# Reordering the last layer of a four-layer graph network, with its second mean squares on ScalarE

### Which function is being tuned?

```python
def _layernorm(x): ...                       # over the last axis, eps 1e-5, no gain or bias
x = _layernorm(x + L0(x, adj, ...))          # two graph convolutions, then four LSTMs over windows
x = _layernorm(x + L1(x, adj, ...))          # two residual graph convolutions:
#   h = relu(h @ w_loop + adj @ (h @ w_neigh) + b), twice, then (x + h) / 2
x = _layernorm(x + L2(x, adj, ...))          # A_hat @ x, W1, batch-norm, relu, W2, batch-norm
x = _layernorm(x + L3(x, adj, W, a))
def L3(h, adj, W, a):
    Wh = h @ W
    e = (Wh @ a1)[:, :, None] + (Wh @ a2)[:, None, :]
    e = where(e >= 0, e, 0.2 * e)
    e = where(adj == 0, -inf, e)
    return softmax(e, -1) @ Wh
```

### What was edited?

It has five parts. (1) In the trail's neighbour product, each of the two banks is split and handed on by itself. (2) The inputs of the last layer are loaded during the third layer's last block, into the space of the adjacency's high part, and ScalarE's exponential table is loaded there. (3) The second batch-norm's parameters are computed at the head of the last layer's block. (4) The mean over the features is taken out of W3 once, so that the sum that the final layer-norm sees has no mean; its mean squares are eight ScalarE squares with a sum along the row for each batch, instead of VectorE statistics, and the scaling has no shift. (5) The order of the last layer is written out call by call for all eight batches; the first batches use other PSUM banks, and in the last batch VectorE takes three of the eight masks and half of the output scaling, and the store goes in two halves.

```diff
-        def node_major(bank, features, w, first=True):
+        def node_major(bank, features, w, first=True, nodes=range(NT)):
...
+                done(nc.vector.tensor_reduce(wm[:, :], STG[:, :], AX_X, ALU.add))
+                done(nc.vector.tensor_scalar(wm[:, :], wm[:, :], 1.0 / D, None, ALU.mult))
+                done(nc.vector.tensor_scalar(W3[:, 0:D], STG[:, :], wm[:, 0:1], None, ALU.subtract))
...
         def pe_trail_neigh(pe, l, layer):
             at.reach(pe, l, (1, 3)[layer])
-            node_major(PT, F1, M[:, 3 + 2 * layer, :]).then_inc(pt.sem, 1)
+            node_major(PT, F1, M[:, 3 + 2 * layer, :], nodes=range(4)).then_inc(first_pe.sem, 1)
+            node_major(PT, F1, M[:, 3 + 2 * layer, :], nodes=range(4, NT)).then_inc(pt.sem, 1)
...
             if u == 3:
                 if l:
+                    first_pe.reach(act, l, 1)
+                    nc.scalar.activation(flat(N1h[:, 0:4, :]), PS[:, PT, :], ACT.Copy).then_inc(first_hi.sem, 1)
                     pt.reach(act, l, 3)
-                    nc.scalar.activation(flat(N1h[:, :, :]), bank2(PT), ACT.Copy).then_inc(at.sem, 1)
+                    nc.scalar.activation(flat(N1h[:, 4:NT, :]), PS[:, PT + 1, :], ACT.Copy).then_inc(at.sem, 1)
...
+                    first_hi.reach(dve, l, 1)
+                    dve_low(flat(N1l[:, 0:4, :]), PS[:, PT, :], flat(N1h[:, 0:4, :])).then_inc(first_lo.sem, 1)
                     at.reach(dve, l, 2)
-                    dve_low(flat(N1l[:, :, :]), bank2(PT), flat(N1h[:, :, :])).then_inc(dt_.sem, 1)
+                    dve_low(flat(N1l[:, 4:NT, :]), PS[:, PT + 1, :], flat(N1h[:, 4:NT, :])).then_inc(dt_.sem, 1)
...
                     sp.dma_start(NAT2[n % 2][:, :], adj[n * P:(n + 1) * P, :]).then_inc(nat_in[n % 2], 16)
+                    if n >= 2:
+                        xa_in.reach(sp, n - 3)
+                        sp.dma_start(flat(XA[:, n - 2]), x1_dram[n - 2]).then_inc(xa_in.sem, 16)
...
+                nc.scalar.preload_act_table(ACT.Exp)
...
-        with nc.Block() as block:
-            batch_norm_params(block, [(2, flat(S2[:, :, :]), C_G2, C_BE2)], 10, 2)
...
+        FRONT_BANKS = [(PB, PB + 1), (0, 1)] + [(PF, PF)] * (B - 2)
+        LAST = B - 1
+        LAST_ON_DVE = (3, 5, 7)
...
+                def row_squares(b):
+                    sum_ok.reach(act, b)
+                    out_ok.reach(act, b - 2)
+                    opow.reach(act, b - 2)
+                    for t in range(NT):
+                        ins = nc.scalar.activation(XO[b % 2][:, t, :], XR[b % NR][:, t, :], ACT.Square, scale=1.0 / math.sqrt(D),
+                                                   accum_out=OV3[:, b % 2, t:t + 1])
+                    ins.then_inc(ovar.sem, 1)
...
-                for i in range(-5, B):
-                    maximum(i + 2, 0)
-                    added(i + 4, 1)
-                    maximum(i + 2, 1)
-                    score(i + 1, 2)
...
-                    front_stats(i + 4)
-                    out_stats(i)
-                    score(i + 2, 0)
-                    added(i + 5, 0)
-                    score(i + 2, 1)
+                batch_norm_dve(dve, BN2, 10, 2)
...
+                added(0, 0)
+                added(0, 1)
+                added(1, 0)
+                front_stats(0)
+                added(1, 1)
+                added(2, 0)
+                front_stats(1)
...
+                score(7, 6)
+                score(7, 7)
+                mask(7, 3)
+                mask(7, 5)
+                mask(7, 7)
+                totals(7)
+                mixed(7)
+                out_scale(7, 1)
```

More of the change, by code:

```diff
@@ L1375, in _, with batch_norm_pool @@
+        def batch_norm_pool(pool, groups, base_dve, base_pool):
+            for k, (r, _, _, _) in enumerate(groups):
+                pool.wait_ge(bn_dve, base_dve + 2 * k + 2)
+                nc.gpsimd.tensor_tensor(bnp[:, r, 2:3], bnp[:, r, 5:6], neg_half[:, 0:1], ALU.pow).then_inc(bn_pool, 1)
+        BN1 = [(0, flat(S1[:, 0]), C_G1, C_BE1), (1, flat(S1[:, 1]), C_G1 + 1, C_BE1 + 1)]
+        BN2 = [(2, flat(S2[:, :, :]), C_G2, C_BE2)]
+        with nc.Block() as block:
             @block.vector
@@ new lines, in _ @@
+                features(0, 0)
+                front_scale(1, 1)
+                row_terms(0)
+                features_taken(0)
+                features(1, 0)
+                features(1, 1)
+                slopes(0, 0)
+                front_scale(2, 0)
+                normal(4)
+                taken(1)
+                features(2, 0)
+                front_scale(2, 1)
+                slopes(0, 1)
+                slopes(1, 0)
+                slopes(1, 1)
+                normal(5)
+                exponential(0, 0)
@@ new lines, in _ @@
+                exponential(0, 1)
+                features(2, 1)
+                exponential(0, 2)
+                front_scale(3, 0)
+                taken(2)
+                exponential(0, 3)
+                normal(6)
+                exponential(0, 4)
+                exponential(0, 5)
+                exponential(0, 6)
+                slopes(2, 0)
+                front_scale(3, 1)
+                slopes(2, 1)
+                features(3, 0)
+                front_scale(4, 0)
+                exponential(0, 7)
@@ new lines, in _ @@
+                features(3, 1)
+                front_scale(4, 1)
+                features(4, 0)
+                exponential(1, 0)
+                features(4, 1)
+                taken(3)
+                exponential(1, 1)
+                squares(0)
+                exponential(1, 2)
+                exponential(1, 3)
+                normal(7)
+                exponential(1, 4)
+                row_squares(0)
+                exponential(1, 5)
+                exponential(1, 6)
+                out_scale(0, 0)
@@ new lines, in _ @@
+                exponential(1, 7)
+                slopes(3, 0)
+                front_scale(5, 0)
+                exponential(2, 0)
+                front_scale(5, 1)
+                slopes(3, 1)
+                exponential(2, 1)
+                taken(4)
+                exponential(2, 2)
+                out_scale(0, 1)
+                exponential(2, 3)
+                exponential(2, 4)
+                row_squares(1)
+                slopes(4, 0)
+                features(5, 0)
+                exponential(2, 5)
@@ new lines, in _ @@
+                exponential(2, 6)
+                features(5, 1)
+                exponential(2, 7)
+                front_scale(6, 0)
+                slopes(4, 1)
+                front_scale(6, 1)
+                taken(5)
+                exponential(3, 0)
+                features(6, 0)
+                exponential(3, 1)
+                features(6, 1)
+                squares(1)
+                exponential(3, 2)
+                squares(2)
+                row_squares(2)
+                exponential(3, 3)
@@ new lines, in _ @@
+                exponential(3, 4)
+                slopes(5, 0)
+                front_scale(7, 0)
+                exponential(3, 5)
+                slopes(5, 1)
+                out_scale(1, 0)
+                exponential(3, 6)
+                out_scale(1, 1)
+                exponential(3, 7)
+                front_scale(7, 1)
+                taken(6)
+                exponential(4, 0)
+                exponential(4, 1)
+                squares(3)
+                slopes(6, 0)
+                exponential(4, 2)
@@ new lines, in _ @@
+                slopes(6, 1)
+                features(7, 0)
+                exponential(4, 3)
+                features(7, 1)
+                exponential(4, 4)
+                exponential(4, 5)
+                out_scale(2, 0)
+                exponential(4, 6)
+                exponential(4, 7)
+                exponential(5, 0)
+                out_scale(2, 1)
+                row_squares(3)
+                taken(7)
+                exponential(5, 1)
+                exponential(5, 2)
+                exponential(5, 3)
@@ new lines, in _ @@
+                squares(4)
+                exponential(5, 4)
+                row_squares(4)
+                exponential(5, 5)
+                out_scale(3, 0)
+                exponential(5, 6)
+                exponential(5, 7)
+                exponential(6, 0)
+                out_scale(3, 1)
+                slopes(7, 0)
+                exponential(6, 1)
+                exponential(6, 2)
+                slopes(7, 1)
+                squares(5)
+                exponential(6, 3)
+                exponential(6, 4)
@@ new lines, in _ @@
+                exponential(6, 5)
+                exponential(6, 6)
+                exponential(6, 7)
+                row_squares(5)
+                exponential(7, 0)
+                exponential(7, 1)
+                out_scale(4, 0)
+                out_scale(4, 1)
+                exponential(7, 2)
+                exponential(7, 3)
+                exponential(7, 4)
+                exponential(7, 5)
```

(354 more changed lines are left out.)

616 lines of the change are left out of this document (319 added, 297 removed).

### Where does the old version spend its time?

The page is one execution under the profiler, slowest core; times in us unless marked ns, Lnnn a source line. Parts: engine busy times, 40 slices in busy tenths (PEclk is TensorE's granted clock), DMA queues, the critical chain, the costliest instruction groups (busy, mean ns, idle before and its releaser), DMA issues. The chain is left out here.

```text
span 1217.7 us, 16321 instructions
## 1 busy us (share of the span) xinstructions
PE 1084.5 (89%) x5930; PEld 920.6 (76%) x5930; DVE 729.1 (60%) x1600; ACT 528.4 (43%) x914; POOL 361.8 (30%) x328
## 2 busy tenths in 40 slices
PE   5897899999999999999999979989996568888875
PEld 5676778878878878878878768877883248888875
DVE  6634654564564564564563654634645669999993
ACT  3376343343343343343343433332337156666755
POOL 1100101031031031031030030200716438788985
PEclk9999899999999999999999989999998778889897
DMA  8010000010010010010020000010103320000002
GB/s 262 1 35 1 18 1 1 18 34 0 17 34 0 17 34 0 17 34 0 17 69 0 17 35 18 1 35 18 52 1 103 105 69 1 1 9 28 19 18 70
DMA packets 34684, 36.91 MB, mean 30 GB/s; under 512 B 1309, under 2 KB 29002, under 8 KB 34634
## 3 DMA queue, kind: packets, MB, share of 16 engines
q1 hardware_dynamic: 34512, 36.25, 9.4%
q10 hardware_dynamic: 90, 0.02, 0.0%
q0 software_dynamic: 32, 0.00, 0.0%
HBM read 27.88 MB, written 8.39 MB: 30 GB/s over the span
## 5 line engine op out<-in xcount | busy, mean ns | idle before, releaser
L789 ACT ACTIVATE gate<-PS,cols 128x256 f32<-128x256 f32 (+2 forms) x312 | 155.8, 566 | 208.0 <-PE PS L94 196.7
L1842 PE MATMUL PS<-wh,v 128*128 128x129 f32 x1024 | 137.0, 299 | 14.6 <-DVE xr L1761 11.5
L1842 PEld LDWEIGHTS PS<-wh,v 128*128 128x128 f32 x1024 | 134.0, 215 | 16.0 <-ACT v L1601 13.4
L1685 POOL TENSOR_TENSOR v<-v,PENT 128x1024 f32<-128x1024 f32 x64 | 135.3, 2134 | 19.5 <-DVE v L1744 19.5
L92 PE MATMUL PS<-XSh,WIh 128*128 128x256 f32 (+2 forms) x312 | 116.8, 374 | 16.9 <-DVE XSl L834 7.5
L844 DVE TENSOR_TENSOR IG<-gate 128x256 f32<-128x256 f32 (+2 forms) x48 | 24.0, 499 | 172.5 <-ACT gate L789 172.5
L92 PE MATMUL PS<-ATh,N0h 128*128 128x512 f32 x320 | 126.9, 397 | 0.0
L592 POOL TENSOR_SCALAR VE<-MV 128x8 f32<-128x8 f32 x16 | 6.9, 433 | 400.7 <-DVE MV L534 400.7
L93 PE MATMUL PS<-ATl,N0h 128*128 128x512 f32 x320 | 125.2, 391 | 0.0
L94 PE MATMUL PS<-ATh,N0l 128*128 128x512 f32 x320 | 124.9, 390 | 0.0
L92 PE MATMUL PS<-ATh,N1h 128*128 128x512 f32 x256 | 106.4, 416 | 7.9 <-DVE N1l L871 7.9
(11 more groups left out here) (251 smaller groups left out, 2370.9 us busy)
## 6 DMA issues: line engine op xcount, KB each, us to landing
NAT<-in_adj_dram SPq DMA_DIRECT2D x8, 512.0 KB, 8.5
XL<-in_x_dram SPq DMA_DIRECT2D x8, 512.0 KB, 4.4
x_dram<-Z SPq DMA_DIRECT2D x8, 512.0 KB, 3.0
XA<-x_dram SPq DMA_DIRECT2D x8, 512.0 KB, 3.2
out_dram<-xo SPq DMA_DIRECT2D x8, 512.0 KB, 3.2
XN<-in_x_dram SPq DMA_DIRECT2D x7, 512.0 KB, 3.7
XL<-x_dram SPq DMA_DIRECT2D x4, 512.0 KB, 4.2
Z<-x_dram SPq DMA_DIRECT2D x4, 512.0 KB, 3.9
```

The source lines that it names most:

```text
L789: nc.scalar.activation(gates[g][:, 0:n], PS[:, g, 0:n], ACT.Tanh if g == GATE_G else ACT.Sigmoid, bias=col(C_LSTM + 4 * (p - 1) + g)).then ...
L1685: nc.gpsimd.tensor_tensor(V[j][:, :], V[j][:, :], PENT[:, j, :], ALU.add).then_inc(m_ok.sem, 1)
L1842: mm = nc.tensor.matmul(att(t), V[j][:, t * P:(t + 1) * P], WH[b % NW][:, j, :], start=(j == 0 and t % 3 == 0), stop=(j == NT - 1), skip_g ...
```

### What were the times without the change?

| | |
|---|---|
| time, median of 3 runs | 1219.44 us (1218.46 to 1219.93) |
| the profiled execution | 1219.49 us, span 1217.7 us |
| PE / DVE / ACT / POOL busy | 1084.5 / 729.1 / 528.4 / 361.8 us |
| time slices 33 to 40 of 40 (the last layer is in them), DVE | 6 9 9 9 9 9 9 3 tenths |
| chain that ended last, share of the span | DVE 9%, PE 8%, issue 2%, ACT 1%, POOL 1% |

### Faster or slower?

The edit saved 2.8% of the run time.

The changed kernel takes 1184.45 us, median of 4 runs (1182.49 to 1186.90), against 1219.31 us before: a ratio of 0.9716, with a 95% interval of 0.9696 to 0.9735, or 34.9 us less. The profiled execution took 1182.49 us with a span of 1180.7 us, 37.0 us shorter than the span before.

A forecast was written before the change was run, and what follows sets the result against it. The prediction took VectorE to bound the last layer and summed 9 + 12 + 6 + 4 = 31 us, less 1 us for loads: 1219.4 - 30 = 1189 us, with 1174 to 1206 in 8 of 10 cases.

The forecast's parts named there:

- VectorE sets the pace of the last layer: Last layer, 985 to 1204 us: VectorE was taken as the pacing engine, busy 199.80 of 219 us, against TensorE's 185.03.
- the 16 us counted: Second layer-norm's statistics removed from VectorE in the last layer: about 18 us, of which 16 counted because neighbours overlap.
- 9 us net for the steady part: Last layer's steady part: about 9 us gained, from 16 us of VectorE statistics removed and about 7 us added.
- the 7 us of added work: Added to VectorE in the last layer: three masks, half of one batch's scalings in front and half behind, one copy.
- 12 us at the start: Start of the last layer: 12 of 28 us gained by shared block, earlier loads and table, and four batches filling waits.
- 6 us for three masks less on GpSimd in the last batch: End of the last layer: three of eight GpSimd masks, 2134 ns each, move to VectorE, gaining 6 us.
- The split scalings and stores and the longer squares: End of the last layer: split scalings and stores give 2 us, longer squares take 2 to 3 us back.
- 4 us for the split neighbour product: Fused layers: TensorE waits 7.9 us for the low part of the neighbour product; halving it should give 4 us.
- 1 us lost by the earlier loads: Last layer's input loads now share the queue with the adjacency loads, costing 1 us.
- 37 us of squares on ScalarE: Last layer: 64 added squares with sum reads take ScalarE 37 us, which fit its 80 idle us.
- the way to a slower kernel through them: In-order ScalarE queue puts squares ahead of exponentials TensorE needs, ending at about 1226 us; slower was given 0.06.

### Why was the prediction right, and where its terms were off?

The forecast was 1189 us, in a range of 1174 to 1206, and the kernel took 1184.45 us, 34.9 us less than before where 30 were forecast. The main cause is in the last layer: VectorE has less to do there, and the new order lets that count. From the first to the last batch's totals the layer takes 150.4 us instead of 171.2; 16.1 us of that are work that VectorE no longer has, and 4.7 us are idle time of VectorE that went. The side cause is the split of the neighbour product in the fused layers, 10.3 us. The direction and the engine that sets the pace were right. That the sum came so near is in part luck: terms that were off went both ways.

**VectorE sets the pace of the last layer, and the moved statistics are its gain: right, but half of the reason.** With the statistics back on VectorE in the new order the kernel took 1198.8 us, 14.4 us more, close to the 16 us counted. But the same move alone, in the old order, took 1214.8 us, a gain of 4.6 us, and leaving the statistics out there altogether gave 1210.8 us. The stretch from the first batch's mix with the residual to the last's shows why. The rows are the kernel before, the old order without statistics, the new order with the statistics on VectorE, and the changed kernel; columns: us in all; busy us of PE, PEld, DVE, ACT and POOL with their instructions; clock; DMA share and GB/s.

```profile
1033.72:1203.75 170.03, 147.90 (x1164) 144.37 (x1164) 154.67 (x393) 110.95 (x185) 144.02 (x139) 0.90 0.06 17
1034.65:1198.94 164.29, 143.49 (x1164) 139.51 (x1164) 139.75 (x280) 106.70 (x184) 140.95 (x125) 0.93 0.06 18
1022.42:1186.26 163.84, 139.36 (x1144) 136.21 (x1144) 152.21 (x357) 100.67 (x176) 132.78 (x113) 0.95 0.07 20
1019.25:1168.57 149.32, 133.96 (x1144) 131.25 (x1144) 138.65 (x244) 115.61 (x286) 133.67 (x113) 0.98 0.06 19
```

In the old order 14.9 us less work on VectorE made the stretch only 5.7 us shorter; its idle time grew from 15.4 to 24.5 us. In the new order 13.6 us less work made it 14.5 us shorter, with 11.6 and 10.7 us of idle time. A busy share of 137.00 in 140.8 us had made VectorE look like the only limit. Beside it ran a ring through TensorE, mix, sums, linear product, transposes, scores, mix, which the fixed order of the two engines closed: its first two turns take 26.97 and 27.13 us with the statistics and without them. Some 3 us of such a turn, by the pace of the matmuls behind, are TensorE's clock, which fell to 0.50 after its own waits in the ring. The new order issues a batch's transposes, maxima and scores further ahead, and VectorE's wait for the transposes in the last layer shows the ring open, first the kernel before, then the changed kernel (us in all, times, longest):

```profile
DVE v L1744 <- PE PS L125: 7.3, 5, 2.6
DVE VT L2029 <- PE PS L125: 2.5, 2, 1.4
```

How much of the gain is the clock's alone, no run shows. In the last four of the seven turns the changed kernel's chain runs mostly through TensorE's sums (16.17 us of the last turn's 18.8), so there TensorE sets the pace more than VectorE.

Apart from the squares and from the split, all the rest of the change brought 10.2 us (1219.3 - 1198.8, less the split's 10.3), the squares alone 4.6, and both together 24.6 (1219.3 - 1194.7): nearly 10 us come only from having both. How the 10.2 us divide among the order, the earlier loads and the shared block was not tried.

**9 us net for the steady part (16 us less of statistics, 7 us more of masks, scalings and a copy): too small.** It gave 20.8 us. What failed is the 7 us of added work: the front half of a batch's scaling, the copy and the last scaling lie outside this stretch, and the three masks fall into its last part, behind the last row maximum, where VectorE had been idle for 11.5 of 30.4 us. So the 16 us came whole (16.1 measured). The 4.7 us of idle time that the order took away were no term of the sum.

**12 us at the start: too large.** From the second batch-norm to the first totals, 6.3 us went. The first maximum comes 4.0 us sooner after the batch-norm (23.4 against 27.4 us). Of these, 1.8 us lie ahead of the first batch's batch-norm output (3.9 to 2.1 us, with the 1.3 us load of ScalarE's table gone from there) and 2.2 us in the chain from there to that maximum: batch-norm output, transpose, add, statistics, power, scale, transpose, linear product, transpose. One batch still needs 20.2 of its 22.4 us for it; work on other batches fills its waits, but does not make it much shorter.

**6 us for three masks less on GpSimd in the last batch: too large.** With all eight on GpSimd the kernel took 1187.2 us, 2.8 us more, within the overlap of the runs. TensorE's last 128 matmuls run 16.17 us without a pause either way, behind the mix of the batch before; what was counted was the length of the masks, not the wait that ends last. The split scalings and stores and the longer squares were to cancel, and did: behind the last totals it is 14.1 us before and 14.0 us with all masks on GpSimd, by one profile of each.

**4 us for the split neighbour product: too small.** With the product whole again the kernel took 1194.7 us, 10.3 us more. TensorE's waits for the low part fell from 7.9 us in seven pieces to one of 1.7 us, not by half: it can start after a copy of 0.58 us and a low part of 0.68 us for half of the product, instead of 1.01 and 1.22 us for the whole. In the fused layers TensorE's idle time fell by 6.5 us in all (32.3 to 25.8) and its busy time by 2.4 us; some of the latter is a fall of the clock that did not come, told below.

**1 us lost by the earlier loads: 2.6 us.** The block they share grew from 39.0 to 41.6 us; GpSimd's waits on the adjacency loads there came to 7.2 us in five pieces, 6.3 and 0.9 us for the two buffers, against one of 5.1 us. The loads were not tried alone.

**37 us of squares on ScalarE, and the way to a slower kernel through them: the work was mis-sized, and the path not taken.** Eight squares with their sums take 2.45 us, some 20 us for all 64, since the read of a sum (190 ns) overlaps the next square. Without any squares the kernel took 1182.9 us, 1.6 us less.

### What carries over to other kernels?

An engine that is busy 97% of a stretch, as VectorE was here, need not be the only thing that holds it: follow the chain of work around one turn of the pipeline, and see whether a ring through another engine's fixed order takes the same time. Taking work away gives its full length only where no such ring stands beside it, and a new order gives its full gain only when the work fits in it, so the two are measured together and apart. Look at the clock in such a ring too: here waits of 0.8 to 1.6 us on TensorE were followed by sums at half the clock, about 3 us of a turn of 27. At the end of a kernel, ask which engine runs without a pause into the last result; work taken off any other bought little here (2.8 us where 6 were counted).

### What was not expected of the hardware?

Masks on VectorE and on GpSimd hold each other up. In the changed kernel's last batch VectorE's three masks, with both operands in SBUF, took 1219 to 3157 ns each, and GpSimd's three at that time 7.30 us, while six of them took 12.59 us with VectorE's masks gone, 2.1 us each. GpSimd's masks beside VectorE's scores, which read one operand from PSUM, kept to 2.13 us. The Trainium skill, "SBUF — State Buffer", section "SBUF: two separate sides", says that a VectorE instruction with two inputs from SBUF and a GpSimd instruction that reads SBUF take turns on a shared pair of ports, each for its whole length. By that rule, the trace agrees: 3157 ns is more than one GpSimd mask of 2138 ns, and the shortest, 1219 ns, has met none.

After the longer of two waits at the same place the clock fell. In the kernel before TensorE waited 3.5 us for a low part (Al) up to 798.10 us, and was then granted 0.68 of full speed on average over the next 4 us, between its levels of 1.2 and 2.4 GHz; its 128x512 matmuls took 628 ns there instead of 396. The stretches around it, with the columns of the stretches above (us in all, busy times, clock, DMA):

```profile
794.00:798.00 4.00, 0.60 (x6) 0.41 (x4) 2.31 (x3) 1.97 (x2) 0.10 (x1) 1.00 0.74 261
798.00:802.00 4.00, 3.90 (x12) 3.10 (x13) 3.97 (x7) 1.11 (x1) 0.00 (x0) 0.68 0.01 3
802.00:810.00 8.00, 8.00 (x33) 6.10 (x32) 0.89 (x2) 0.00 (x0) 0.00 (x0) 0.95 0.00 0
```

In the changed kernel the wait at that place was 3.0 us, up to 788.95 us, and the clock stayed at full speed:

```profile
786.00:794.00 8.00, 5.05 (x22) 4.10 (x23) 7.30 (x10) 2.66 (x3) 0.00 (x0) 1.00 0.38 131
794.00:798.00 4.00, 4.00 (x17) 2.94 (x16) 0.00 (x0) 0.00 (x0) 0.00 (x0) 1.00 0.00 0
```

All eight traces agree. In the four kernels with the neighbour product handed on whole, the changed kernel with the split alone taken back among them, the wait was 3.5 us and the clock over the next 4 us 0.61 to 0.67; in the four with the split it was 3.0 us and the clock 1.00. In the last layer of the kernel before, no single wait of that length stood ahead of the fall: the clock was 0.50 after three waits of 0.78, 0.78 and 1.57 us within 4.4 us.
